# Reordered front of a fused attention and mixture-of-experts kernel

**Trace summary.** The page is one execution under the profiler, slowest core; times in us unless marked ns, Lnnn a source line. Parts: engine busy times, 40 slices in busy tenths (PEclk is TensorE's granted clock), DMA queues, the critical chain, the costliest instruction groups (busy, mean ns, idle before and its releaser), DMA issues.

```text
span 178.9 us, 2978 instructions
## 1 busy us (share of the span) xinstructions
PE 112.5 (63%) x676; PEld 95.7 (54%) x676; DVE 95.9 (54%) x383; ACT 66.6 (37%) x170; POOL 89.5 (50%) x107
## 2 busy tenths in 40 slices
PE   2788306456340008999988999998999899830000
PEld 2667206355220006787967887896877798820000
DVE  4456870739898103475554658454356684464013
ACT  4173415306112045644633565464454554500000
POOL 8534874477447787777000277000000677776740
PEclk9999955555555556999999999999999999996555
DMA  3999991101411101134333146242242344355411
GB/s 82 301 397 390 399 420 80 44 20 44 117 31 44 58 32 46 57 105 141 93 94 88 46 133 149 73 111 56 59 117 77 91 131 121 88 159 123 103 44 59
DMA packets 21464, 21.57 MB, mean 121 GB/s; under 512 B 2299, under 2 KB 18376, under 8 KB 21192
## 3 DMA queue, kind: packets, MB, share of 16 engines
q1 hardware_dynamic: 19400, 17.18, 29.5%
q0 software_dynamic: 2048, 4.20, 9.0%
HBM read 11.28 MB, written 10.09 MB: 119 GB/s over the span
## 4 chain that ended last, share of the span: by engine, by line
PE 54%; issue 14%; DVE 12%; DMA 7%; POOL 7%; ACT 2%; POOLq 1%; SPq 1%; DVEq 0%
PE bank L967 13%; PE bank L946 9%; PE bank L949 7%; PE bank L947 7%; PE bank L958 6%; PE bank L892 4%; PE bank L934 3%; POOL x_sorted L396 3%; DMA xT<-x_cols 3%; DMA xt<-x_sorted 2%; POOL w_raw L406 2%; DVE x L628 2%; PE bank L912 2%; DVE attn L610 2%; DMA w_raw<-y_sorted,slots 1%
## 5 line engine op out<-in xcount | busy, mean ns | idle before, releaser
L406 POOL DMA_INDIRECT w_raw<-y_sorted,slots x32 | 32.5, 1017 | 54.6 <-DMA y_sorted<-ob 45.8
L396 POOL DMA_INDIRECT x_sorted<-xn,slots x32 | 31.9, 996 | 13.9 <-issue 11.2
L777 DVE TENSOR_TENSOR y<-bank,sg 128x256 f32<-128x256 f32 x53 | 22.2, 423 | 29.9 <-ACT sg L507 28.6
L507 ACT ACTIVATE sg<-bank 128x256 f32<-128x256 f32 x53 | 20.4, 385 | 42.9 <-PE bank L949 42.9
L946 PE MATMUL bank<-w,xhT 128*128 x53 | 24.1, 455 | 15.2 <-ACT xhT L500 10.7
L967 PE MATMUL bank<-w,yT 128*128 x212 | 28.4, 276 | 1.2 <-DVE ob L785 0.7
L967 PEld LDWEIGHTS bank<-w,yT 128*128 128x128 f32 x212 | 25.9, 192 | 1.6 <-issue 1.6
L949 PE MATMUL bank<-w,xlT 128*128 x53 | 21.4, 404 | 0.0
L947 PE MATMUL bank<-w,xhT 128*128 x53 | 21.3, 403 | 0.0
L946 PEld LDWEIGHTS bank<-w,xhT 128*128 128x128 f32 x53 | 10.2, 192 | 19.7 <-issue 18.3
L485 ACT ACTIVATE xn<-x,nbias,rstd 128x128 f32<-128x128 f32 x16 | 6.6, 482 | 29.6 <-DVE nbias L659 29.6
(11 more groups left out here) (114 smaller groups left out, 155.7 us busy)
## 6 DMA issues: line engine op xcount, KB each, us to landing
xt<-x_sorted SPq DMA_DIRECT2D x25, 128.0 KB, 2.6
y_sorted<-ob SPq DMA_DIRECT2D x25, 128.0 KB, 1.8
w_raw<-w_cols SPq DMA_DIRECT2D x4, 512.0 KB, 7.2
x_sorted<-zeros SPq DMA_DIRECT2D x2, 960.0 KB, 13.5
x_sorted<-zeros SPq DMA_DIRECT2D x1, 1472.0 KB, 14.4
x<-x_rows SPq DMA_DIRECT2D x4, 256.0 KB, 7.4
xT<-x_cols SPq DMA_DIRECT2D x4, 256.0 KB, 7.5
w<-w_cols SPq DMA_DIRECT2D x1, 1024.0 KB, 11.4
```

What stands on the lines that cost most here:

```text
L396: nc.gpsimd.indirect_dma_start(out=x_sorted[g], out_offset=bass.IndirectOffsetOnAxis(ap=slots[:, b, i:i + 1], axis=0), in_=xn2[:, b * J + ...
L406: nc.gpsimd.indirect_dma_start(out=ga[:, b, i, :], out_offset=None, in_=y_sorted[g], in_offset=bass.IndirectOffsetOnAxis(ap=slots[:, b, i: ...
L507: nc.scalar.activation(sg[:, k % NSG, :], h_ps[k % 2][:, 0:F], ACT.Silu).then_inc(s_sg, 1)
L777: nc.vector.tensor_tensor(y[:, k % NY, :], h_ps[k % 2][:, F:2 * F], sg[:, k % NSG, :], ALU.mult).then_inc(s_y, 1)
```

**Starting point.**

| what | us |
|---|---|
| median of 3 runs (lowest, highest) | 182.08 (181.04, 183.7) |
| the profiled execution's own time, and its span | 180.64, 178.9 |
| busy in the span: PE, DVE, ACT, POOL | 112.5, 95.9, 66.6, 89.5 |
| PE busy from 22.0 to 67.0 us | 14.4 |
| PE busy from 67.0 to 119.0 us | 48.61 |
| PE busy from 124.0 to 157.0 us | 30.70 |
| first expert product starts, last one-tile output copy ends | 67.02, 158.98 |

**Task.**

```python
# x (4, 512, 128), ctx (4, 77, 128); 8 experts, 2 chosen per token, w1 (8, 512, 128), w2 (8, 128, 256)
n = layernorm(x)
q, k, v = n @ Wq.T + bq, ctx @ Wk.T + bk, ctx @ Wv.T + bv
x = x + softmax(q @ k.T) @ v                      # no scale
h_in = layernorm(x)
probs = softmax(h_in @ router_w.T)                # router over 8 experts
topk_w, sel = top_k(probs, 2)
h = einsum('td,eid->tei', h_in, w1)
y = h[..., 256:] * silu(h[..., :256])
out = einsum('tei,ehi,te->th', y, w2, combine)    # combine: topk_w at sel, else 0
return x + out
```

**Change tried.** Loads: the x of batch 2 moves ahead of the last two parts of w1. Front: batch 0 runs ahead of batch 1's steps on PE, ScalarE and VectorE, and the value projection is split in two halves. The low parts of w1 of experts 6 and 7 move from GpSimd to VectorE. Batch 3's weighing of values, its statistics, choice, ranks, slots and normalisation move into the loop (pairs 0 and 1). GpSimd's second normalisation of batch 3 now stands behind the first half of batch 2's scatters. The expert numbers of the next pair are read into PE's registers right behind the products of the present pair and no longer behind the contraction.

```diff
--- before.py
+++ after.py
@@ -75,7 +75,8 @@
     NOB = 4
     STORE_LAG = 4
     W_PACK = 2
-    TANH_AT = [5, PFIRST[1] + 3, PFIRST[2] + 2]
+    W1_POOL = 6
+    TANH_AT = [6, PFIRST[1] + 3, PFIRST[2] + 2]
     COMB_AT = [PFIRST[2] + 1]
 
     ctx = ExitStack()
@@ -203,6 +204,10 @@
         def av_of(b, j):
 
             return av_ps[:, j * XV:(j + 1) * XV] if j < J - 1 else sc_of(b)[:, J * SC:J * SC + XV]
+
+        def v_of(i):
+
+            return v_ps[0:KEYS, 0:2 * XW] if i == 0 else w_ps[0:KEYS, P:P + 2 * XW]
 
         def pos_of(b):
 
@@ -225,7 +230,7 @@
             sem("s_k_ps"), sem("s_k"), sem("s_wr_ps"), sem("s_wr"), sem("s_u_ps"), sem("s_u"), sem("s_bvw"))
         s_m_ps, s_m, s_cb_ps, s_cb, s_v_ps, s_v = (
             sem("s_m_ps"), sem("s_m"), sem("s_cb_ps"), sem("s_cb"), sem("s_v_ps"), sem("s_v"))
-        s_w1hi, s_w1lo = sem("s_w1hi"), sem("s_w1lo")
+        s_w1hi, s_w1lo_p, s_w1lo_v = sem("s_w1hi"), sem("s_w1lo_p"), sem("s_w1lo_v")
         s_half, s_st, s_mv, s_veps, s_rstd = (
             sem("s_half"), sem("s_st"), sem("s_mv"), sem("s_veps"), sem("s_rstd"))
         s_sc_ps, s_xw, s_score, s_nmax, s_exp, s_rsum = (
@@ -316,16 +321,16 @@
             load_rows(1)
             load_cols(1)
             load_w1(1)
+            load_rows(2)
+            load_cols(2)
             load_w1(2)
             load_w1(3)
-            load_rows(2)
-            load_cols(2)
             fill(0)
             load_rows(3)
             load_cols(3)
             sp.dma_start(w2[:], w2_cols).then_inc(s_w2, 16)
-            fill(1)
-            fill(2)
+            for g in range(1, G):
+                fill(g)
 
             for q in range(PAIRS + STORE_LAG):
                 if q < PAIRS:
@@ -384,7 +389,7 @@
                 pool.wait_ge(s_w1hi, e + 1)
                 at = e * 4 * F
                 nc.gpsimd.tensor_tensor(w1[:, at + 2 * F:at + 4 * F], w1_raw[:, e, :],
-                                        w1[:, at:at + 2 * F].bitcast(fp32), ALU.subtract).then_inc(s_w1lo, 1)
+                                        w1[:, at:at + 2 * F].bitcast(fp32), ALU.subtract).then_inc(s_w1lo_p, 1)
 
             def scatter(b, c):
                 g = group_of[b]
@@ -409,12 +414,12 @@
                         bounds_check=NT[g] * P - 1).then_inc(s_ga[b], 16)
 
             first_norm(0)
-            first_norm(1)
             split_w1(0)
             split_w1(1)
-            first_norm(2)
+            first_norm(1)
             split_w1(2)
             split_w1(3)
+            first_norm(2)
             second_norm(0)
             first_norm(3)
             split_w1(4)
@@ -423,12 +428,10 @@
             scatter(0, 1)
             split_w1(5)
             second_norm(2)
-            split_w1(6)
-            split_w1(7)
             scatter(1, 0)
             scatter(1, 1)
+            scatter(2, 0)
             second_norm(3)
-            scatter(2, 0)
             scatter(2, 1)
             scatter(3, 0)
             scatter(3, 1)
@@ -516,20 +519,20 @@
 
             move_k(0)
             move_keys(0)
-            move_k(1)
             round_w1(0)
             round_w1(1)
+            move_k(1)
             move_xw(0)
             softmax_exp(0)
+            round_w1(2)
+            round_w1(3)
+            move_eT(0)
             move_keys(1)
-            round_w1(2)
-            move_eT(0)
-            round_w1(3)
-            move_xw(1)
-            softmax_exp(1)
             round_w1(4)
             round_w1(5)
             normalise(0)
+            move_xw(1)
+            softmax_exp(1)
             move_eT(1)
             round_w1(6)
             round_w1(7)
@@ -539,9 +542,8 @@
             normalise(1)
             move_xw(3)
             softmax_exp(3)
+            normalise(2)
             move_eT(3)
-            normalise(2)
-            normalise(3)
 
             for q in range(-1, PAIRS + 1):
                 if 0 <= q < PAIRS:
@@ -551,6 +553,8 @@
                     round_x(q + 1)
                 if q >= 1:
                     move_yT(q - 1)
+                if q == 1:
+                    normalise(3)
                 for g in range(G):
                     if q == TANH_AT[g]:
                         router_tanh(g)
@@ -593,13 +597,12 @@
                 nc.vector.tensor_copy(u_cols, w_ps[:, E:2 * E]).then_inc(s_u, 1)
                 nc.vector.tensor_copy(vb[:, D:XW], w_ps[0:KEYS, 2 * E:3 * E]).then_inc(s_bvw, 1)
 
-            def move_v():
-                dve.wait_ge(s_v_ps, 1)
+            def move_v(i):
+                dve.wait_ge(s_v_ps, i + 1)
                 dve.wait_ge(s_bv, 16)
                 dve.wait_ge(s_bvw, 1)
-                for i, ps in enumerate((v_ps[0:KEYS, 0:2 * XW], w_ps[0:KEYS, P:P + 2 * XW])):
-                    nc.vector.tensor_tensor(v[:, 2 * i:2 * i + 2, 0:XW], ps.rearrange("k (b d) -> k b d", d=XW),
-                                            vb[:].unsqueeze(1).to_broadcast([KEYS, 2, XW]), ALU.add).then_inc(s_v, 1)
+                nc.vector.tensor_tensor(v[:, 2 * i:2 * i + 2, 0:XW], v_of(i).rearrange("k (b d) -> k b d", d=XW),
+                                        vb[:].unsqueeze(1).to_broadcast([KEYS, 2, XW]), ALU.add).then_inc(s_v, 1)
 
             def scores(b):
                 dve.wait_ge(s_sc_ps, b + 1)
@@ -717,6 +720,13 @@
                 nc.vector.tensor_reduce(tab_e[:, g * NTMAX:g * NTMAX + n], ge[:, g, 0:n, :], AX.X,
                                         ALU.add).then_inc(s_tabe, 1)
 
+            def split_w1(e):
+                dve.wait_ge(s_w1[e // W_PACK], 16)
+                dve.wait_ge(s_w1hi, e + 1)
+                at = e * 4 * F
+                nc.vector.tensor_tensor(w1[:, at + 2 * F:at + 4 * F], w1_raw[:, e, :],
+                                        w1[:, at:at + 2 * F].bitcast(fp32), ALU.subtract).then_inc(s_w1lo_v, 1)
+
             def span(g):
                 return slice(GROUPS[g][0] * J, (GROUPS[g][-1] + 1) * J)
 
@@ -788,40 +798,37 @@
             centre_wq()
             move_wr()
             first_stats(0)
+            rep_bv()
             scores(0)
-            rep_bv()
+            move_u()
             first_stats(1)
-            move_u()
-            scores(1)
-            move_v()
-            first_stats(2)
+            move_v(0)
             attend(0)
             second_stats(0)
             select(0)
-            first_stats(3)
+            first_stats(2)
             keep_ranks(0)
             pack(0)
             norm_bias(0)
-            scores(2)
+            scores(1)
+            move_v(1)
+            first_stats(3)
             attend(1)
             second_stats(1)
             select(1)
+            scores(2)
             keep_ranks(1)
-            scores(3)
+            tile_table(0)
+            for e in range(W1_POOL, E):
+                split_w1(e)
             norm_bias(1)
-            tile_table(0)
             attend(2)
             second_stats(2)
             select(2)
+            scores(3)
             keep_ranks(2)
             pack(1)
             norm_bias(2)
-            attend(3)
-            second_stats(3)
-            select(3)
-            keep_ranks(3)
-            pack(2)
-            norm_bias(3)
 
             split_x(0)
             for q in range(PAIRS + 2):
@@ -832,8 +839,16 @@
                     split_x(q + 1)
                 if q >= 2:
                     move_o(q - 2)
+                if q == 0:
+                    attend(3)
+                    second_stats(3)
+                    select(3)
+                if q == 1:
+                    keep_ranks(3)
+                    pack(2)
+                    norm_bias(3)
                 for g in range(1, G):
-                    if q == 1 + g:
+                    if q == 2 + g:
                         tile_table(g)
                 for g in range(G):
                     if q == TANH_AT[g] - 1:
@@ -873,12 +888,12 @@
                 pe.wait_ge(s_bvrep, 1)
                 nc.tensor.matmul(w_ps[0:KEYS, 2 * E:3 * E], bv_rep[:], wr_c, start=True, stop=True).then_inc(s_u_ps, 1)
 
-            def project_values():
+            def project_values(i):
                 pe.wait_ge(s_u, 1)
                 pe.wait_ge(s_bvw, 1)
-                for b in range(B):
-                    o = (v_ps if b < 2 else w_ps)[0:KEYS, (b % 2) * XW + (0 if b < 2 else P):][:, 0:XW]
-                    last = nc.tensor.matmul(o, context(b * KEYS, (b + 1) * KEYS), wv_ext, start=True, stop=True)
+                for b in (2 * i, 2 * i + 1):
+                    last = nc.tensor.matmul(v_of(i)[:, b % 2 * XW:(b % 2 + 1) * XW],
+                                            context(b * KEYS, (b + 1) * KEYS), wv_ext, start=True, stop=True)
                 last.then_inc(s_v_ps, 1)
 
             def score(b):
@@ -902,7 +917,7 @@
                 last.then_inc(s_eT_ps, 1)
 
             def weigh_values(b):
-                pe.wait_ge(s_v, 2)
+                pe.wait_ge(s_v, b // 2 + 1)
                 pe.wait_ge(s_vones, 1)
```

(25 more changed lines are left out.)

**Predicted.** The prediction took the loop to be bound by batch 3's normalisation, waiting for GpSimd's root behind scatters. From 182.1 us: tile 4 earlier -4.6, products done -0.7, half clock +1.7, reads -3.0, giving 175.5 us, between 171 and 180.5.

**Outcome.** Run time went down by 4.6%.

The changed kernel takes 172.5 us (171.04 to 173.35, 10 runs) against 181.73 us (10 runs of the kernel before, measured beside it): 0.954 of the time, 95% interval 0.949 to 0.959, which is 8.4 us less (7.5 to 9.3). The ratio and its interval are taken from the fast runs alone, so they give less than the 9.2 us between the two medians. The profiled execution took 172.79 us and its span is 171.0 us, against 178.9.

A forecast was written before the change was run, and what follows sets the result against it.

The forecast's parts named there:

- The stop inside the loop: Expert loop, pair 1: VectorE's bias and ScalarE's normalisation of batch 3 wait for GpSimd's root behind twelve scatters; earlier start not kept.
- Its size: Silu of tile 4 on ScalarE: starts near 69.8 us, 4.6 us earlier than before, with the first scatter at 50.3 us.
- The second cold start: PE in the middle of the loop: stands still for some 6 us, then restarts at half clock, costing about 1.7 us.
- The lead at the restart: PE when the stop ends: products of tiles 4 and 5 are already done, worth about 0.7 us.
- The register reads: PE before a tile's first product: reading expert numbers behind long products removes most of 4.5 us idle; 3.0 taken.
- The way to a slower time: Front's new order delays batch 1: first scatter 3 us later, root near 73.5, about 184 us; slower by over 2%: 0.05.
- The sum: Whole kernel: 182.1 - 4.6 - 0.7 + 1.7 - 3.0 = 175.5 us, between 171 and 180.5.

**Why the prediction was right, and which of its terms missed.**

**The main cause.** In the kernel before, the expert loop could not begin until ScalarE had normalised batch 3, which waited for a reciprocal root that GpSimd took behind eight scatters. The change moves batch 3's attention, slots and normalisation into pairs 0 and 1 of the loop. The silus of four tiles are then done before that root ends, and the silu of tile 4 starts at 66.92 us instead of 74.44, 7.5 us earlier, though the root itself ends at 65.13 against 64.57. From there to the last tile's copy both kernels take the same 84.1 to 84.2 us. Two runs show it from both sides: the changed kernel with batch 3's part put back ahead of the loop took 182.04 us, 1.004 of before (1.000 to 1.007), and the kernel before with this part alone moved took 174.69 us, 0.962 of before (0.955 to 0.970). The whole change took 172.5 us against 181.73.

**The stop inside the loop: right.** The prediction said that starting the loop some 12 us or more earlier would not be kept, since VectorE's bias and ScalarE's normalisation at pair 1 wait for the same root, now behind twelve scatters. The first product came at 51.20 us (53 to 55 were forecast) instead of 67.02, 15.8 us earlier, and only half of that was left at tile 4. With the root taken behind eight scatters instead, it ended at 60.08 us and the kernel took 169.3 us, 0.936 of before (0.927 to 0.944). So taking the root behind twelve scatters and not eight costs the changed kernel about 3 us.

**Its size: too small.** The prediction put the first scatter of batch 1 at 50.3 us and the silu of tile 4 at 69.8, 4.6 us earlier than before. They came at 48.59 and 66.92. Of the 2.9 us by which the silu was earlier than forecast, 1.7 are the scatter's. Batch 1 attended 3.0 us earlier, as estimated (30.98 against 33.95 us). What the estimate lacked is seen on VectorE. In the kernel before, the slots of batches 1 and 2 were worked out while GpSimd split two parts of w1 (48.30 to 50.78 us); VectorE's timeline there:

```profile
48.70 0.89 DVE L673 TENSOR_TENSOR total<-seen 128x8 f32<-128x8 f32 x1
49.62 1.19 DVE L677 TENSOR_SCALAR tot_i<-total 128x8 int32<-128x8 f32 x1
50.84 0.17 DVE L679 TENSOR_SCALAR til<-tot_i 128x8 int32<-128x8 int32 x1
```

After, with GpSimd idle at that time:

```profile
45.92 0.17 DVE L676 TENSOR_TENSOR total<-seen 128x8 f32<-128x8 f32 x1
46.12 0.17 DVE L680 TENSOR_SCALAR tot_i<-total 128x8 int32<-128x8 f32 x1
46.32 0.17 DVE L682 TENSOR_SCALAR til<-tot_i 128x8 int32<-128x8 int32 x1
```

The same two small operations took 2.1 us beside GpSimd's and 0.34 us alone; the third, begun after GpSimd had ended, took 0.17 both times. The two long ones ended at 49.59 and 50.81 us, and GpSimd's two parts, 1.24 us each, at 49.54 and 50.78. It was not the only time: in the kernel before, the bias of batch 0 took 1.11 us and ended at 26.14, beside a part that ended at 26.12; after, it took 0.16. Moving two of GpSimd's parts to VectorE, where both took 1.28 us, also took these 1.7 us out of the chain. The Trainium skill, GPSIMD Engine Reference, section Key points, says that GpSimd shares its SBUF interfaces with VectorE and contends with instructions that read two SBUF inputs or run in a two-port mode. The first of the two adds two inputs from SBUF, and its length agrees; which mode the second ran in, no run shows. No run changed GpSimd's work alone, so the 1.7 us are read from the traces and not isolated by an experiment. The other 1.2 us lie behind the first scatter: the twelve took 15.1 us (48.59 to 63.73) where 15.6 were counted, and from the root's end to the silu it was 1.8 us (65.13 to 66.92) where 2.6 were counted.

**The second cold start: it came, and cost less than charged.** The prediction expected PE to stand still for some 6 us in the loop and charged 1.7 us for the half clock behind it. PE idled 3.79 us ahead of pair 3's first product, and from 69.02 us the products took 0.63 us each, as at half clock (1.2 GHz), where they had taken 0.40. From the silu of tile 6 to that of tile 8 the loop took 4.98 us (68.98 to 73.96), against 3.29 before (77.59 to 80.88). These 1.7 us are not all clock: PE also stood idle for 0.57 us ahead of the row transposes there, and not in the kernel before, which leaves 1.1. Two runs with the reads behind the contraction give 1.3: the changed kernel with only the reads put back idled 3.45 us, fell to half clock and took 4.70 us for this stretch; the kernel before with only batch 3 moved idled 0.66 us, kept its clock and took 3.37. With the root behind eight scatters PE idled 1.25 us, the products stayed at 0.40 us, and the last copy gained 1.3 us beyond what tile 4 had gained. So the clock costs about 1.2 us. The Trainium skill, TensorE: Matmul & The Clock Gate, section HAM oscillation — how this bites in real kernels, describes this pattern: a wait in a loop lets the clock fall, and the next stretch begins cold. The traces agree in the main: the fall follows the two longer waits only (3.79 and 3.45 us, not 0.66 and 1.25), and it shows 1.05 us into the next stretch (67.97 to 69.02), not at its start.

**The lead at the restart: larger than said.** The prediction counted 0.7 us for the products of tiles 4 and 5 being done when the stop ends. The silu of tile 6 came 2.06 us after that of tile 4 (68.98 - 66.92) against 3.15 before (77.59 - 74.44), so 1.1 us.

**The register reads: wrong.** The prediction took 3.0 us for reading the expert numbers behind the products, out of 4.5 us of idle time, of which the reads' own part was at most 3.8. With the reads put back in the changed kernel it took 173.32 us, 0.955 of before (0.948 to 0.962), against 0.954 (0.949 to 0.959) with them moved: no difference that these runs can tell. The step that failed is that idle time ahead of an instruction would vanish if its cause were moved. In the changed kernel 3.9 us of idle time stand ahead of the row transposes, which follow the reads now; with the reads put back, 4.9 us stand ahead of the first products. The wait went with the read. By the traces the move gives at most the 1.0 us between the two.

**The way to a slower time: it did not come.** The prediction feared that the new order would delay batch 1, so that its first scatter came 3 us later than before. It came 4.5 us earlier. The scatters of batch 0 did start later (30.07 us against 28.82), but the scatters of batch 1 started at 48.59, right behind VectorE's last slots at 48.56. The prediction's own prices would have ended batch 3's root at 73.0 us in that case (53.1 + 3 + 15.6 + 1.3), not near 73.5.

**The sum: inside the range partly by luck.** 175.5 us were forecast, 6.6 less than before; measured are 172.5 us, 8.4 less by the ratio (7.5 to 9.3), and the two profiled spans differ by 7.9. The misses partly cancelled: the silu of tile 4 gained 2.9 us more than forecast, the lead 0.4 more and the clock cost 0.5 less, and the reads gained 3.0 less, if nothing is counted for them. The terms as measured, 7.5 + 1.1 - 1.2, make 7.4 us. The 0.5 us that are left to 7.9, 0.2 in the rest of the loop and 0.3 behind it, are not assigned.

**What the rest of the change is worth.** The new front, with the loads, the w1 parts and GpSimd's order, brought nothing by itself (the 182.04 us above). There the first scatter of batch 1 came 4.5 us earlier, but four more scatters ahead of the root took 5.1, so this says nothing of the front with the root behind eight scatters, which was not tried with batch 3 ahead of the loop. On top of batch 3's move the front brings about 2 us (174.69 to 172.5; 1.5 by the ratios, whose intervals overlap a little), and with the root behind eight scatters about 5 us (174.69 to 169.3). The reason is that the last wait changes: with the old front VectorE reached batch 3's bias only at 67.08 us and the root was not what ended last (64.94); with the new front VectorE had the slots at 62.43 and waited for the root at 65.13. Which of the reorderings in the front carries this was not tried apart.

**What to carry to other kernels.**

When work is moved into a loop to start the loop sooner, follow the value that this work itself waits for: the loop will stop there, and the gain is the work done before that point, not the earlier start. Read which of two producers ends last after the change, and what stands ahead of it in its engine's queue: here twelve scatters ahead of one small root, where eight would do, cost 3 us of the gain. Idle time ahead of an instruction can move along with its cause and not vanish: moving the register reads left 3.9 us of it, where 4.9 stood with the reads put back.

**What the runs showed of the hardware that was not expected.**

The row of granted clocks can fail to show half clock. The page after has 9s from the start to 68 us:

```profile
PEclk9999999999999999699999999999999999995555
```

Yet two transposes of 128x128 took 0.66 us there (at 48.60) and 0.41 us later (at 106.55), and the products of pair 0 took 0.63 us and later ones 0.40. In the profile of the same kernel with only the reads put back, the row has 5s from 21 to 56 us, with the same lengths (0.66 us at 48.58, 0.63 at 51.77):

```profile
PEclk9999955555555999699999999999999999995555
```

Twelve executions of the changed kernel gave mean granted clocks of 0.941 twice and 0.83 to 0.852 otherwise, with 172.79 and 173.31 us for the two, within the range of the rest. The Trainium skill, TensorE: Matmul & The Clock Gate, section Seeing it yourself, warns that the clock events in a trace have been seen to be unreliable. The runs agree, and the length of a known matmul is the better witness.
